# Gated FFN inside the attention loop: eight groups of two row tiles, two slots a chunk, two alternating PSUM banks

## What was changed

A group is now two tiles (256 rows), so there are eight groups. A chunk takes two slots; both its parts lie side by side in one PSUM bank, and chunks alternate between the two banks. `HF` holds two chunks of 256 columns. The gate's own semaphore is gone: tanh waits until both parts are done. The tanh stands two slots and the hidden product three slots after the slot in which the chunk starts (before: one and four). One down pass of eight slots follows the up part. The number of up matrix products doubles, with 256 columns each instead of 512.

```diff
-GROUP = 4
+GROUP = 2
 WINDOW = GROUP * HEADS
...
 UP_AT = WINDOW + 24
-DOWN_AT = 2 * WINDOW + 7
+DOWN_AT = UP_AT + 2 * HC1 + 3
...
-SLOTS = DOWN_AT + 2 * PAIR + (NT // GROUP - 1) * WINDOW + 2
+SLOTS = DOWN_AT + PAIR + (NT // GROUP - 1) * WINDOW + 2
...
-            return (grp, r // 4, r % 4) if 0 <= grp < NT // GROUP and r < 4 * HC1 else None
+            return (grp, r // 2, r % 2) if 0 <= grp < NT // GROUP and r < 2 * HC1 else None
...
-                    else:
-                        pe.wait_ge(tanhed, n)
-                if part == 2 and half == 0:
-                    if j == 0 and grp:
-                        pe.wait_ge(final, grp * GROUP)
-                    elif j:
-                        pe.wait_ge(hidden, n)
-                weights = place(up_position(grp, j), (2 * c + which) * P, P)
-                for v in range(2):
-                    ins = nc.tensor.matmul(pG[:, which, :], weights, XT[:, v, c, :],
-                                           start=(c + v == 0), stop=(c + v == DC))
-                if c == DC - 1:
-                    ins.then_inc((gated, upped)[which], 1)
+                    if j >= 2:
+                        pe.wait_ge(hidden, n - 1)
+                    elif grp:
+                        pe.wait_ge(final, (grp - 1) * GROUP + j + 1)
+                for c in range(2 * half, 2 * half + 2):
+                    weights = place(up_position(grp, j), (2 * c + which) * P, P)
+                    for v in range(2):
+                        ins = nc.tensor.matmul(pG[:, j % 2, which * GROUP * P:(which + 1) * GROUP * P], weights, XT[:, v, c, :],
+                                               start=(c + v == 0), stop=(c + v == DC))
+                if which and half:
+                    ins.then_inc(upped, 1)
...
-                dve.wait_ge(upped, n + 1)
                 dve.wait_ge(tanhed, n + 1)
-                nc.vector.scalar_tensor_tensor(out=HF[:], in0=HF[:], scalar=1.0, in1=pG[:, 1, :],
+                nc.vector.scalar_tensor_tensor(out=HF[:, n % 2], in0=HF[:, n % 2], scalar=1.0, in1=pG[:, j % 2, GROUP * P:],
                                                op0=ALU.add, op1=ALU.mult).then_inc(hidden, 1)
...
-                        due = up_due(s - 4)
+                        due = up_due(s - 3)
                         if due and due[2] == 0:
                             hide(*due[:2])
...
-                act.wait_ge(gated, n + 1)
-                if n:
-                    act.wait_ge(hlow, n)
-                nc.scalar.activation(HF[:], pG[:, 0, :], ACT.Tanh, scale=0.5 / XSCALE).then_inc(tanhed, 1)
+                act.wait_ge(upped, n + 1)
+                if n >= 2:
+                    act.wait_ge(hlow, n - 1)
+                nc.scalar.activation(HF[:, n % 2], pG[:, j % 2, 0:GROUP * P], ACT.Tanh, scale=0.5 / XSCALE).then_inc(tanhed, 1)
...
-                due = up_due(s - 1)
-                if due and due[2] == 0:
-                    tanh(*due[:2])
                 due = up_due(s - 3)
                 if due and due[2] == 0:
                     keep_high_hidden(*due[:2])
+                due = up_due(s - 2)
+                if due and due[2] == 0:
+                    tanh(*due[:2])
```

More of the change, by code:

```diff
@@ L1175 @@
 STATS_AT = GAIN_AT + 4
-NORMALIZE_AT = (WINDOW + 2, WINDOW + 5 - 16, WINDOW + 14 - 32, WINDOW + 19 - 48)
-X_TURN_AT = (WINDOW + 4, WINDOW + 7 - 16, WINDOW + 16 - 32, WINDOW + 21 - 48)
+NORMALIZE_AT = (WINDOW + 15, WINDOW + 19 - 16)
+X_TURN_AT = (WINDOW + 17, WINDOW + 21 - 16)
 UP_AT = WINDOW + 24
-DOWN_AT = 2 * WINDOW + 7
+DOWN_AT = UP_AT + 2 * HC1 + 3
 PAIR = 8
@@ L1183 @@
 HSCALE = 2 * XSCALE
-SLOTS = DOWN_AT + 2 * PAIR + (NT // GROUP - 1) * WINDOW + 2
+SLOTS = DOWN_AT + PAIR + (NT // GROUP - 1) * WINDOW + 2
+SPAN = 3 * HC1 + 1
 PLACES = 8
@@ L1217, in attention_and_ffn @@
         HT = t.sb("HT", [P, 2, HC1, GROUP * P], F16)
-        HF = g.VM
+        HF = g.VM[:].rearrange("p (a n) -> p a n", a=2)
         moments, rstd, shift = t.sb("moments", [P, NT, 2]), t.sb("rstd", [P, NT]), t.sb("shift", [P, NT])
@@ L1221, in attention_and_ffn @@
         X = g.X
-        XT = g.X[:, KEPT:KEPT + DC, :].rearrange("p s n -> p (s n)").bitcast(F16).rearrange("p (v c n) -> p v c n", v=2, c=DC)
+        XT = g.X[:, KEPT:KEPT + DC // 2, :].rearrange("p s n -> p (s n)").bitcast(F16).rearrange("p (v c n) -> p v c n", v=2, c=DC)
         places = g.X[:, KEPT + DC:KEPT + DC + 4, :].rearrange("p s n -> p (s n)").bitcast(F16)
@@ L1241, in attention_and_ffn @@
             t.sem(k) for k in ("powered", "widened", "rooted", "shifted", "xn", "x_turned", "xt"))
-        gated, upped, tanhed, hidden, drawn, final = (
-            t.sem(k) for k in ("gated", "upped", "tanhed", "hidden", "drawn", "final"))
+        upped, tanhed, hidden, drawn, final = (
+            t.sem(k) for k in ("upped", "tanhed", "hidden", "drawn", "final"))
         xhigh, hhigh, hlow = t.sem("xhigh"), t.sem("hhigh"), t.sem("hlow")
@@ L1273, in up_due, with down_position @@
             grp, r = divmod(s - UP_AT, WINDOW)
-            return (grp, r // 4, r % 4) if 0 <= grp < NT // GROUP and r < 4 * HC1 else None
+            return (grp, r // 2, r % 2) if 0 <= grp < NT // GROUP and r < 2 * HC1 else None
         def down_due(s, half):
             grp, r = divmod(s - DOWN_AT, WINDOW)
-            pair, r = divmod(r, PAIR)
-            if not 0 <= grp < NT // GROUP or pair > 1 or r == PAIR - 1:
+            if not 0 <= grp < NT // GROUP or r >= PAIR - 1:
                 return []
             step, count = 2 * r + half, 2 * HC1
-            return [(grp, pair, i // 2, i % 2) for i in range(step * count // STEPS, (step + 1) * count // STEPS)]
+            return [(grp, i // 2, i % 2) for i in range(step * count // STEPS, (step + 1) * count // STEPS)]
         def up_position(grp, j):
-            return 4 * HC1 * grp + 2 * j
-        def down_position(grp, pair, j):
-            return 4 * HC1 * grp + 2 * HC1 + pair * HC1 + j
+            return SPAN * grp + 2 * j
+        def down_position(grp, j):
+            return SPAN * grp + 2 * HC1 + j
         def loads_on(position):
-            return sum(p % (4 * HC1) >= 2 * HC1 or p % 2 == 0 for p in range(position, -1, -PLACES))
+            rests = [p % SPAN for p in range(position, -1, -PLACES)]
+            return sum(2 * HC1 <= rest < 3 * HC1 or rest < 2 * HC1 and rest % 2 == 0 for rest in rests)
         def place(position, first=0, width=D):
@@ L1300, in used @@
         def used(position):
-            grp, r = divmod(position, 4 * HC1)
+            grp, r = divmod(position, SPAN)
             if r < 2 * HC1:
                 return upped, grp * HC1 + r // 2 + 1
-            return drawn, 2 * grp * HC1 + r - 2 * HC1 + 1
+            return drawn, grp * HC1 + min(r - 2 * HC1, HC1 - 1) + 1
         @block.sync
@@ L1321, in load_up, with load_down @@
                 sp.dma_start(place(position, 0, 2 * D), up_scratch[j]).then_inc(w_in[position % PLACES], 16)
-            def load_down(grp, pair, j):
-                position = down_position(grp, pair, j)
+            def load_down(grp, j):
+                position = down_position(grp, j)
                 sp.wait_ge(*used(position - PLACES))
@@ L1354, in _ @@
                 for half in range(2):
-                    for grp, pair, j, i in down_due(s + DOWN_AHEAD, half):
+                    for grp, j, i in down_due(s + DOWN_AHEAD, half):
                         if i == 0:
-                            load_down(grp, pair, j)
+                            load_down(grp, j)
                 q = tile_due(s, HEADS + 1)
@@ L1361, in _ @@
                     sp.dma_start(X[:, q % KEPT, :], x_scratch[:, q - KEPT, :]).then_inc(x_in[q % KEPT], 16)
[L1362 to L1368, removed]
+                grp = at_slot(s, DOWN_AT + PAIR - 1, WINDOW, NT // GROUP)
+                if grp is not None:
+                    for q in range(grp * GROUP, grp * GROUP + GROUP):
+                        sp.wait_ge(final, q + 1)
+                        sp.dma_start(out[:, q, :], X[:, q % KEPT, :]).then_inc(stored[q % KEPT], 16)
             for k in range(KEPT):
@@ L1437, in turn_rows, with up @@
                     misc_read.append((xt, m + 1))
-            def up(grp, j, part, half):
-                which, c = part // 2, part % 2 * 2 + half
+            def up(grp, j, which, half):
                 n = grp * HC1 + j
-                if part == 0 and half == 0:
+                if which == 0 and half == 0:
                     position = up_position(grp, j)
@@ L1447, in up, with down @@
                         pe.wait_ge(xt, (grp + 1) * GROUP)
-                        if grp:
-                            pe.wait_ge(final, grp * GROUP - 1)
-                    else:
-                        pe.wait_ge(tanhed, n)
-                if part == 2 and half == 0:
-                    if j == 0 and grp:
-                        pe.wait_ge(final, grp * GROUP)
-                    elif j:
-                        pe.wait_ge(hidden, n)
```

(28 more changed lines are left out.)

## The computation

```python
x = x + tanh(g_xattn[1]) * _L1_xattn_ref(_layernorm(x), ctx_2048, ...)  # 16 heads, 2048 keys
x = x + tanh(g_ffn[1]) * _L1_ffn_ref(_layernorm(x), w1, w2, w3)

def _L1_ffn_ref(x, w1, w2, w3):          # d = 512, h = 1408
    x1 = _bitlinear(x, w1)
    x2 = _bitlinear(x, w2)
    hidden = jax.nn.sigmoid(x1) * x2
    return _bitlinear(hidden, w3)
```

## Where the time went without the edit

| what | value |
|---|---|
| median of three runs | 1552.35 us (1549.71 to 1552.95) |
| profiled execution, its own time | 1550.23 us |
| span of the profile | 1548.3 us |
| VectorE (DVE) busy | 1248.1 us, 81% |
| TensorE (PE) busy | 1167.0 us, 75% |
| ScalarE (ACT) busy | 985.6 us, 64% |
| GpSimd (POOL) busy | 812.5 us, 52% |
| VectorE busy from 900 to 1000 us, within the attention | 95.10 us of 100 |
| VectorE busy from 1440 to 1460 us, behind it | 1.38 us of 20 |

### Its profile

The page is one execution under the profiler, slowest core; times in us unless marked ns, Lnnn a source line. Parts: engine busy times, 40 slices in busy tenths (PEclk is TensorE's granted clock), DMA queues, the critical chain, the costliest instruction groups (busy, mean ns, idle before and its releaser), DMA issues.

```text
span 1548.3 us, 24267 instructions
## 1 busy us (share of the span) xinstructions
PE 1167.0 (75%) x8124; PEld 569.4 (37%) x8240; DVE 1248.1 (81%) x2125; ACT 985.6 (64%) x1099; POOL 812.5 (52%) x775
## 2 busy tenths in 40 slices
PE   2888865889776537777777787788788788778896
PEld 1444432444332203333333344344344344333342
DVE  5899995779474349999999999989999989998121
ACT  3969965967366536676666676756777756767130
POOL 5445530000130027777777777866877867777320
PEclk9989977999899855766776999999999999999898
DMA  7756635200397535555555555666655665555422
GB/s 278 246 158 193 183 78 168 75 1 1 133 326 236 194 106 183 176 173 175 171 168 184 178 179 176 192 199 198 195 187 177 198 217 192 185 189 168 126 89 88
DMA packets 281626, 260.96 MB, mean 169 GB/s; under 512 B 58785, under 2 KB 225697, under 8 KB 278690
## 3 DMA queue, kind: packets, MB, share of 16 engines
q1 hardware_dynamic: 269538, 255.13, 51.5%
q10 hardware_dynamic: 11968, 4.33, 1.1%
HBM read 162.80 MB, written 96.60 MB: 168 GB/s over the span
## 4 chain that ended last, share of the span: by engine, by line
POOL 36%; issue 16%; PE 7%; DVE 3%; ACT 1%; DMA 1%; POOLq 0%; SPq 0%; DVEq 0%; ACTq 0%
POOL at_ET L1612 27%; POOL at_nbias L1603 4%; PE at_pG L1476 3%; PE at_pG L1459 2%; DVE at_SS L1516 2%; POOL at_HT L1653 2%; POOL at_ON L1621 1%; DVE at_EW L1525 1%; ACT at_E L1703 1%; PE at_pM L1423 0%; POOL at_rstd L1641 0%; POOL at_OT L1661 0%; DVE X L1562 0%; POOL at_wp L1597 0%; DMA at_wp<-in_Wp 0%
## 5 line engine op out<-in xcount | busy, mean ns | idle before, releaser
L1703 ACT ACTIVATE at_E<-at_SS,at_nbias 128x2048 uint8<-128x2048 f32 x256 | 512.6, 2002 | 263.1 <-POOL at_nbias L1603 262.5
L1516 DVE TENSOR_SCALAR_CACHE_REDUCE at_SS<-at_pS,NQS 128x1024 f32<-128x1024 f32 x512 | 633.9, 1266 | 46.7 <-PE at_pS L1387 45.4
L1612 POOL CAST at_ET<-at_EP 128x2048 f16<-128x2048 uint8 x256 | 484.1, 1891 | 13.3
L1387 PE MATMUL at_pS<-KT,at_QT 128*128 128x512 bf16 x917 | 338.3, 447 | 133.2 <-DVE at_SS L1516 99.2
L1400 PEld LDWEIGHTS at_pO<-VI,at_ET 128*128 128x128 f16 x4096 | 169.7, 100 | 268.6 <-POOL at_ET L1612 159.0
L1400 PE MATMUL at_pO<-VI,at_ET 128*128 128x32 f16 x4096 | 184.3, 181 | 76.3 <-POOL at_ET L1612 56.0
L1459 PE MATMUL at_pG<-X 128*128 128x512 f16 x704 | 199.8, 385 | 1.9 <-DVE X L1553 1.9
L1525 DVE STREAM_TRANSPOSE at_EW<-at_E 128x512 uint32<-128x512 uint32 x256 | 180.6, 706 | 8.5 <-ACT at_E L1703 8.5
L1603 POOL TENSOR_SCALAR at_nbias<-at_low 128x1 f32<-128x1 f32 x256 | 74.0, 289 | 205.3 <-DVE at_SS L1516 195.6
L1387 PEld LDWEIGHTS at_pS<-KT,at_QT 128*128 128x128 bf16 x1024 | 71.8, 101 | 200.6 <-DVE at_SS L1516 131.9
L1476 PE MATMUL at_pG<-X,at_HT 128*128 128x512 f16 x352 | 96.4, 408 | 12.8 <-DVE X L1562 8.4
(11 more groups left out here) (219 smaller groups left out, 1661.2 us busy)
## 6 DMA issues: line engine op xcount, KB each, us to landing
e_scratch<-at_EW SPq DMA_DIRECT2D x256, 256.0 KB, 2.1
at_EP<-e_scratch SPq DMA_DIRECT2D x256, 256.0 KB, 3.0
mx_raw<-in_w SPq DMA_DIRECT2D x16, 1024.0 KB, 7.2
X<-up_scratch SPq DMA_DIRECT2D x44, 256.0 KB, 3.1
X<-down_scratch SPq DMA_DIRECT2D x88, 128.0 KB, 2.7
f_raw<-in_w SPq DMA_DIRECT2D x12, 704.0 KB, 4.0
qr_raw<-in_w SPq DMA_DIRECT2D x12, 704.0 KB, 10.6
kt_scratch<-mx_KTS SPq DMA_DIRECT2D x16, 512.0 KB, 4.9
```

The lines of the kernel that those rows point to most:

```text
L1387: ins = nc.tensor.matmul(pS[:, half, 512 * w:512 * w + 512], QT[:, i, :], g.KT[:, head_of(u), lo:lo + 512], start=True, stop=True)
L1516: nc.vector.tensor_scalar(SS[:, u % RING, half * HALF:(half + 1) * HALF], pS[:, half, :], g.NQS[:, q, h:h + 1], None, ALU.mult, ALU.min, a ...
L1612: nc.gpsimd.tensor_copy(ET[:, r].rearrange("p g k (a j) -> p g k a j", a=4), EP[:, r].bitcast(U8).rearrange("p (a g j k) -> p g k a j", a= ...
L1703: nc.scalar.activation(E[:, u % 2, :], SS[:, u % RING, :], ACT.Exp, bias=nbias[:, h:h + 1], scale=-1.0, accum_out=total[:, q % 2, h:h + 1] ...
```

## Measured

The edit cost 6.2% of the run time.

The kernel takes 1645.62 us (median; 1644.26 to 1648.33) against 1551.03 us before: 1.0617 times as long, 95% interval 1.0587 to 1.0646. The profiled execution took 1648.33 us, with a span of 1646.5 us.

The account below looks back on a forecast made before the run. VectorE was taken to set the pace where the change acts, paying its waits in full. From 1552 us, +80 in attention and -35 in the tail gave 1597, lowered for overlapping waits to 1588 us, range 1555 to 1618.

Parts of the forecast that it names:

- the first mechanism: In attention, the tanh queued on ScalarE behind the exponential makes VectorE wait about 1.2 us per chunk, 88 us.
- VectorE waits for the tanh: At the hidden product in attention: 88 us over about 73 chunks, plus 16 us where another ScalarE copy precedes the tanh.
- VectorE's busy time: In attention, twice as many hidden products, each at over half of 0.65 us, add 6 us.
- VectorE waits for TensorE's scores: In attention, VectorE's existing waits for scores should shrink in return, by about 30 us.
- attention in all: Net of tanh waits, ScalarE copies, added hidden products and shrinking score waits: +80 us.
- the sum, 1597 us: Whole kernel: 1552 us before, plus 80 us added, minus 35 us for the shorter tail.
- other waits might overlap: Other waits may overlap the new tanh wait further, so the forecast was set at 1588 us instead of 1597.
- The tail: After the last head, the half-sized final group and changed group before it shorten the kernel by about 35 us.
- less up work: In the tail, the final group's up part falls from 35.3 to about 18.5 us, counted as 17 us.
- a down pass with its finish: In the tail's final group, one down pass (11.4 us) and its 1.4 us finish go, counted as 13 us.
- the rest: In the tail, the group before has one 12 us pass less but some 7 us more up work: 5 us less.
- TensorE's product columns: On TensorE over the whole kernel, the total columns stay the same.

## Looking back

### Why the prediction was wrong

The direction was right, and so was the first mechanism; the size was not: 1588 us was forecast, 1555 to 1618 as the range, and 1645.6 us measured. The loss over the kernel before (94.6 us) was more than twice the forecast. In the terms used here a slot is one (tile, head) unit of the attention; a chunk's tanh on ScalarE feeds its hidden product on VectorE, and that one's low half, made on GpSimd, feeds the group's down pass on TensorE. Term by term, between the first exponential and the end of the last:

| term, us | forecast | measured |
|---|---|---|
| VectorE waits for the tanh | +104 | +73.4 |
| VectorE's busy time | +6 | +15.4 |
| VectorE waits for TensorE's scores | -30 | +29.6 |
| VectorE waits for the round trip through DRAM | none | +12.3 |
| attention in all (measured: with -0.7 of other waits) | +80 | +130.0 |

**Main cause, forecast.** The largest part of the 94.6 us is a wait: VectorE reaches the hidden product before ScalarE, which has put the tanh behind an exponential of 2.0 us, has made its operand. Forecast: 1.2 us in each of 73 chunks, 88 us, and 16 us more where another ScalarE copy stands ahead of the tanh. Measured: 73.4 us in 69 chunks, 1.06 us each, the delayed ones included. With the tanh alone moved ahead of the exponential, that wait vanished from the attention and the kernel took 1570.2 us, 75 us less. This cause is shown. The term was 31 us too high, and it was luck that this hid half of the miss in the next one. The Trainium skill, page "Trainium Architecture — The Big Picture", section "Inside one NeuronCore", says that each engine has its own instruction stream and that engines synchronize only through semaphores; this trace agrees, and shows what follows: ScalarE stood idle for the bias just ahead of the exponential (0.68 us in one chunk, at 1188.69 us), with the tanh's operand ready since 1181.72 us, because its own list had the exponential first.

**The step that failed.** "VectorE's existing waits for TensorE's scores should shrink in return, by about 30 us." They grew by 29.6 us, from 42.5 to 72.1 us, and a wait of 12.3 us for the DRAM round trip, which had no term, came to it. In most slots the forecast shrinking is there, if smaller: outside the eight slots that follow the start of each down pass these waits fell from about 40 to 21 us. Inside them they rose from about 2 to 51 us. The forecast looked only at what the up part of a group does to a slot. It did not follow the change of groups, which now comes every 32 slots instead of every 64, and where two margins are smaller:

- The last chunk's low half is made four slots behind the chunk's start, and the down pass now begins five slots behind it; before, seven. TensorE arrives at the first down product 3.9 us early in each of the six groups within the attention, where it never waited so before, and since its list is in order, the scores behind that product wait too. With the high and low halves made earlier, that wait went and VectorE's wait for scores fell by 17.5 us, but the wait for the tanh grew by as much and the time stayed (1641.8 us). Together with the other two edits it brought about 20 us, if those two add.
- The first up loads of the next group are issued six slots ahead, while their places still hold down weights in use. The queue stands at that load (31.2 us in the attention, against 2.8 us before), and the attention's round trip through DRAM, next in the same list, stands with it: 30.2 us of idle GpSimd in eleven waits. With the loads three slots ahead instead of six the kernel took 1624.5 us, 21 us less.

At the end the sum, 1597 us, was lowered by another 9 us because other waits might overlap, which took it further from the measured time.

**What was right.** The tail: about 35 us less was forecast, and 36.4 us measured (118.1 to 81.7 us), in its parts too: 17.7 us less up work (17 forecast), 12.8 us for a down pass with its finish (13), and 5.9 us for the rest (5), which was not taken apart. TensorE's product columns are the same, but its busy time rose from 1167.0 to 1210.0 us, at a mean granted clock of 0.858 of full speed instead of 0.876. With the waits taken away it was 1171.8 us at 0.884, with twice the number of up products. So neither the narrower products nor a lower clock accounts for the loss by itself: the clock rose again with edits that leave TensorE's own list as it is.

**The account.** In the profiles: +4.5 us ahead of the attention, +130.0 us in it, -36.4 us behind it. The first of these is in a part that the change doesn't touch and comes and goes between kernels (566.8 to 571.3 us in the six profiles). The three reorderings together (the tanh and the high half ahead of the exponential, the low half ahead of the cast, the up loads three slots later) take 115.8 of the 130.0 us back, and the kernel with them takes 1529.6 us, 1.35% less than the kernel before. So in that order of the lists the smaller groups come out ahead, by the tail; the order that the change came with cost 116 us. What the same reorderings would give the kernel before was not tried; it has neither the wait for the tanh nor the one for the low half in its attention. Of the 14 us that stay there, 7.3 are busy time of VectorE and 6.4 waits for scores; in the slot in which the next group's first product waits for the finish of the last, VectorE waits 2.1 us in each of six groups, and no run took that away.

### What to carry to other kernels

When a chain over several in-order engines is put into fewer slots, check for each of its links where the producer stands in its engine's list against the long instruction of that slot: a 0.4 us tanh behind a 2 us exponential cost 75 us of 1646 here, and ahead of it no wait within the attention. Then follow the one slot in which a phase changes, with every engine and the DMA queue, since margins that sufficed for a group of four tiles were used up by one of two, and a load that must wait for its place holds up all that is queued behind it. And when an edit takes away a wait and the time stays, look for the wait that grew: here -17.5 and +17.1 us.

### What the runs showed that was not expected

Instructions of half the width cost well over half: tanh 582 ns for 512 columns and 369 for 256, the difference on GpSimd 1157 and 670, the hidden product 643 and 382 where it did not wait. Where it waited for ScalarE it is recorded with some 40 ns more (687 and 421), so the busy time of such an instruction is not the same with and without a wait.
